# Idle matrix products between attention and experts, and half-tile down products with a bank each, in a one-core AdaLN attention and mixture-of-experts layer

**Profile.** How to read it: one execution, slowest core, us unless ns; L and a number is a source line. 1 busy time by engine, 2 the same in 40 slices (tenths; PEclk the granted TensorE clock), 3 DMA queues, 4 the chain that set the end, 5 groups by cost and what they waited for, 6 DMA issues and landing times.

```text
span 533.2 us, 11163 instructions
## 1 busy us (share of the span) xinstructions
PE 481.3 (90%) x3562; PEld 268.1 (50%) x3562; DVE 376.8 (71%) x1307; ACT 281.4 (53%) x527; POOL 331.9 (62%) x618
## 2 busy tenths in 40 slices
PE   7699998999999999999999999988489999999920
PEld 3234344355455445454554554444348677777720
DVE  3489988689989999999999999733353234333353
ACT  2400576567667677776776766765252434433300
POOL 5330454445757867867867877696418888775560
PEclk9979999899999999999999999999579999999985
DMA  3688968548656456556454340431563366553069
GB/s 91 184 209 219 292 214 221 152 154 226 174 138 195 141 173 192 153 177 181 112 150 137 90 121 11 121 90 58 163 192 104 127 186 179 167 149 107 1 198 313
DMA packets 70929, 83.49 MB, mean 157 GB/s; under 512 B 8330, under 2 KB 59303, under 8 KB 68438
## 3 DMA queue, kind: packets, MB, share of 16 engines
q1 hardware_dynamic: 51894, 59.60, 39.8%
q10 hardware_dynamic: 13856, 15.15, 8.8%
q0 software_dynamic: 5120, 8.04, 4.6%
HBM read 44.79 MB, written 35.80 MB: 151 GB/s over the span
## 4 chain that ended last, share of the span: by engine, by line
PE 55%; DVE 23%; issue 8%; POOL 4%; DMA 4%; ACT 1%; POOLq 0%; SPq 0%; DVEq 0%; ACTq 0%
PE ps L755 10%; PE ps L775 10%; DVE ps L1164 10%; PE ps L628 8%; PE ps L680 8%; PE ps L653 7%; DVE negmax L1164 2%; DVE ln L1130 2%; POOL slots_dram L1637 2%; PE ps L634 2%; DVE negmax L1168 2%; PE ps L728 2%; PE ps L591 1%; PE ps L765 1%; DMA krows<-k_dram 1%
## 5 line engine op out<-in xcount | busy, mean ns | idle before, releaser
L932 ACT ACTIVATE prob<-ps 128x512 f32<-128x512 f32 (+1 forms) x352 | 181.4, 559 | 81.3 <-PE ps L653 70.0
L1164 DVE CUSTOM_DVE_ANT_0 ps<-ps,maskrow 128x512 f32<-128x512 f32 (+1 forms) x256 | 155.5, 635 | 17.8 <-PE ps L628 16.6
L1591 POOL TENSOR_SCALAR_AFFINE_SELECT prob<-prob 128x128 f32<-128x128 f32 (+2 forms) x308 | 104.0, 349 | 75.6 <-ACT prob L932 69.8
L628 PE MATMUL ps<-krows,qrows 72*128 72x128 bf16 (+3 forms) x512 | 131.0, 306 | 8.8 <-DMA krows<-k_dram 4.2
L653 PE MATMUL ps<-qrows,krows 75*128 75x128 bf16 (+3 forms) x512 | 126.7, 300 | 2.7 <-DMA qrows<-mT 2.5
L628 PEld LDWEIGHTS ps<-krows,qrows 72*128 72x128 bf16 x512 | 45.5, 99 | 84.9 <-DVE negmax L1164 47.2
L680 PE MATMUL ps<-prob,vpad 128*32 128x128 f32 (+3 forms) x1024 | 86.0, 444 | 0.0
L986 ACT ACTIVATE qrows<-ps,b_sb 128x512 f32<-128x512 f32 x64 | 43.6, 688 | 75.4 <-PE ps L755 73.8
L1650 POOL DMA_INDIRECT picks_dram<-qrows,dest x64 | 63.2, 987 | 25.9 <-DVE qrows L1392 14.0
L1637 POOL DMA_INDIRECT slots_dram<-rows,index x64 | 65.4, 1022 | 22.0 <-issue 15.7
L1168 DVE TENSOR_REDUCE negmax<-ps 128x2 f32<-128x512 f32 (+1 forms) x96 | 61.2, 681 | 5.0 <-PE ps L634 5.0
(11 more groups left out here) (145 smaller groups left out, 546.4 us busy)
## 6 DMA issues: line engine op xcount, KB each, us to landing
qrows<-q_dram SPq DMA_DIRECT2D x48, 192.0 KB
krows<-k_dram SPq DMA_DIRECT2D x48, 192.0 KB
slots_dram<-empty ACTq DMA_DIRECT2D x32, 258.0 KB, 4.2
krows<-slots_dram SPq DMA_DIRECT2D x16, 516.0 KB, 5.0
vpad<-in_w SPq DMA_DIRECT2D x30, 256.0 KB, 3.2
k_dram<-kpart SPq DMA_DIRECT2D x40, 128.0 KB, 2.0
rows<-modB SPq DMA_DIRECT2D x8, 512.0 KB, 4.3
picks_dram<-zeros ACTq DMA_DIRECT2D x8, 512.0 KB
```

Source lines behind the costliest of these rows:

```text
L628: last = mm(bank[:, i * w:(i + 1) * w], qrows[0:SROWS, b % 2, h, qb * P:(qb + 1) * P], krows[0:SROWS, b % 2, h, 0:w], start=(i == 0), stop ...
L932: fn(prob[:, s % PRING, 0:w], ps[:, TB + ring(s, TRING), 0:w], ACT.Exp, scale=SCALE)\
L1164: nc.vector.tensor_tensor_reduce(ps[:, SB_ + ring(s, SRING), 0:w], ps[:, SB_ + ring(s, SRING), 0:w], maskrow[:, T - w:T], -1.0, -NEG, ALU. ...
L1591: sel_(out=blk, in_=blk, compare_op=ALU.is_ge, fill=0.0, base=0, pattern=[[0, nh], [1, P]], channel_multiplier=-1).then_inc(S["masked"], 1)
```

**Timings so far.**

| | us |
|---|---|
| median of 3 runs | 533.13 |
| lowest and highest of the runs | 530.73, 534.47 |
| the profiled execution, its own time | 534.96 |
| its span in the trace | 533.20 |
| TensorE busy | 481.3 |
| VectorE, ScalarE, GpSimd busy | 376.8, 281.4, 331.9 |
| mean granted TensorE clock, as a share of full speed | 0.957 |

**Computes.**

```python
h = layernorm(x) * (1 + ca) + sa
x = x + ga * attention(h)                # 16 heads of 8, causal softmax
h = layernorm(x) * (1 + cb) + sb
x = x + gb * moe(h)

def moe(x):                              # N = 4096 tokens, E = 8 experts, K = 2, cap = 1024
    topv, topi = top_k(x @ Wr + br, K)
    gates = softmax(topv)
    buf = the first cap tokens of each expert, in the order of the tokens
    h = gelu(x[buf] @ W1 + b1)           # hidden width 512
    out = (h @ W2 + b2) * gate
    final = zeros.at[buf].add(out)
```

**Change tried.** Two things, in one file.

First, `WARM_AT` gets five entries, 32 idle products in all, into bank 4, once the last exponentials are done (L775's first use of that bank comes later in the same queue): 2 behind the last value products, 4 behind `sums_T`, 3 behind `heads_T`, 20 behind `project`, 3 behind `h2_T` (in a step, the named work is issued ahead of the idle products).

Second, tiles 13 and 14 come down in two halves with a bank each (13 in banks 5 and 7, 14 in banks 4 and 6, and tile 15's quarters in 5, 7, 4, 6), with two signals, two bias additions of 128x256 and the gated products behind each half. `cuts(n)` is 4 for tile 15, 2 for tiles 13 and 14, and 1 for the others; `parts_until(n, j)` is the count of `y_mm` or `y_add` once the part that holds quarter j of tile n is done. The three waits ahead of `down(15)` go into `down`, each ahead of the half or quarter that needs it.

```diff
+def cuts(n):
+
+    return NT if n == 2 * E - 1 else 2 if n >= 2 * E - 3 else 1
+
+
+def parts_until(n, j):
+
+    return sum(cuts(i) for i in range(n)) + j * cuts(n) // NT + 1
...
-WARM_AT = []
+WARM_AT = [(3, 2), (8, 4), (13, 3), (25, 20), (40, 3)]
...
-            return (5, 6, 7, 4)[j] if n == 2 * E - 1 else 4 + n % 2
+            return {2 * E - 1: (5, 7, 4, 6), 2 * E - 2: (4, 4, 6, 6), 2 * E - 3: (5, 5, 7, 7)}.get(n, (4 + n % 2,) * NT)[j]
...
                 if n >= 2:
-                    pe.wait_ge(S["y_add"], n - 1)
+                    pe.wait_ge(S["y_add"], parts_until(n - 2, NT - 1))
                 for j in range(NT):
+                    if n == 2 * E - 3 and j == NT // 2:
+                        pe.wait_ge(S["r_carry"], B)
+                    if n == 2 * E - 2 and j == NT // 2:
+                        pe.wait_ge(S["slot_T"], 2 * E)
+                    if n == 2 * E - 1 and j >= NT // 2:
+                        pe.wait_ge(S["y_add"], parts_until(n - 1, 2 * j - NT))
...
-                    if n == 2 * E - 1 or j == NT - 1:
+                    if (j + 1) * cuts(n) % NT == 0:
                         last.then_inc(S["y_mm"], 1)
...
                 if t == 2 * E - 1:
                     up(t)
-                    pe.wait_ge(S["slot_T"], 2 * E)
-                    pe.wait_ge(S["y_add"], 2 * E - 1)
-                    pe.wait_ge(S["r_carry"], B)
                 down(t)
...
-                    act.wait_ge(S["y_mm"], n - 1)
+                    act.wait_ge(S["y_mm"], parts_until(n - 2, NT - 1))
...
-                dve.wait_ge(S["y_mm"], n + j + 1)
+                w = NT // cuts(n)
+                dve.wait_ge(S["y_mm"], parts_until(n, j))
...
-                tt(ysum[:, j], ps[:, down_bank(n, j), j * P:(j + 1) * P], b2_sb[:, TILES[n][0]], ALU.add)\
-                    .then_inc(S["y_add"], 1)
-                dve.wait_ge(S["y_add"], n + j + 1)
+                tt(ysum[:, j:j + w], ps[:, down_bank(n, j), j * P:(j + w) * P].rearrange("p (j c) -> p j c", j=w),
+                   b2_sb[:, TILES[n][0]:TILES[n][0] + 1, :].to_broadcast([P, w, C]), ALU.add).then_inc(S["y_add"], 1)
+                dve.wait_ge(S["y_add"], parts_until(n, j))
...
-                if n == 2 * E - 1:
+                if cuts(n) > 1:
                     dve.wait_ge(S[f"picked{n % 4}"], 16 * NT * (n // 4))
                     for j in range(NT):
-                        add_bias_of(n, j)
+                        if j * cuts(n) % NT == 0:
+                            add_bias_of(n, j)
                         gated(n, j)
                     return
```

**Outcome.** Change in run time: -0.94%.

Over 16 executions each, side by side, the changed kernel takes 528.44 us and the kernel before 532.90 (medians). The ratio is 0.9906, with a 95% interval from 0.9877 to 0.9934: 5.0 us faster, between 3.5 and 6.6. The forecast was 5.7 us, 527.4.

A forecast was written before the change was run, and what follows sets the result against it. TensorE alone bounds 394.80 to 502.86 us, after a chain of single steps at half clock; GpSimd's scatters bound the end. Clock 4.1 plus tail 1.6 gave 5.7 us: median 527.4, 8-in-10 range 525.0 to 531.0.

The forecast's parts named there:

- The products are hidden: Between attention and experts, idle products fit into TensorE's waits at cost 0; the 20 behind the projection leave 0.8 us.
- The terms where the clock holds: At full clock: projection 0.5, layer norm transposes 0.45, logits 0.84, up(0) 2.3; together 4.1 us earlier.
- The first term: Projection at full clock is 0.86 us shorter; GpSimd's last pause lets only 0.5 us count.
- I take the clock to stay at 1.00.: With the waits filled, TensorE works nearly without a break up to the projection and its clock stays full.
- Rival 1: Clock falls again between the 20 products and up(0), costing 2.3 us; gain 3.4, time 529.7 us; chance 0.22.
- The tail: Tile 13 in halves starts the end's twelve scatters 1.66 us earlier; gain 1.6 us, bounds 0 and 1.66.
- the meeting at tile 15: Scatters need tile 15's first quarter at 509.93; it is ready at 510.0, so the gain cannot exceed 1.6 us.
- Rival 2: The 20 products behind the projection run at half clock and delay layer norm transposes; 2.3 us slower, 535.4 us; chance 0.05.
- Its threshold: The burst behind the projection does harm once over 4.69 us, given as 11 of the 20 products at half clock.
- The transposes: Eight transposes before up(0): by the skill's rule they don't count as work, so the clock would fall; trace undecided.
- The half bias: VectorE's bias per half of tiles 13 and 14: 0.42 us, bounds 0.29 and 0.69; 0.15 more per tile, hidden.

The follow-up runs named there:

- halves only: Changed kernel with no idle products between attention and experts (`WARM_AT` empty), tiles 13 and 14 still in halves; ratio to before 0.9996.
- first waits only: Changed kernel with only the 2, 4 and 3 idle products behind value products, sums and heads, without the 20 and last 3; ratio to before 0.9983.
- burst of 40: Changed kernel with 40 idle products behind the projection instead of 20; ratio to before 1.0010.
- rest filled: Changed kernel with 22 products behind the projection, 4 behind the layer norm's transposes and 5 new ones ahead of up(0); ratio to before 0.9874.
- changed again: The changed kernel, same program, run once more on the third chip beside the kernel before; ratio to before 0.9910.
- products only: Kernel before plus the 32 idle products, tiles 13 and 14 whole; ratio to before 0.9985.
- all waits filled: Changed kernel with more idle products ahead of attention's first scores and ahead of the layer norm's transposes, logits and up(0); ratio to before 0.9862.
- the early waits: Changed kernel with 17 more idle products ahead of the first score and 14 instead of 4 ahead of batch 1's first shifted score; ratio to before 0.9931.

**Why the prediction was right, point by point.**

- **Where the time goes.** The two places are TensorE's chain of single steps between attention and experts, and GpSimd's train at the end. Both are confirmed, and nothing is given back in the 108 us between.
- **The products are hidden.** Right: it is 9.12 to 9.15 us to the layer norm's transposes in all kernels with 20 or 22 products, and 9.14 and 9.12 in the two without a burst where the projection ran at full clock (halves only, first waits only). It was 9.83 before; doubling the 20 cost 3.6 us, where 3.7 were expected.
- **The terms where the clock holds.** Forecast 0.5 + 0.45 + 0.84 + 2.3 = 4.1; the pair of profiles has 0.68 + 0.47 + 0.81 + 2.31 = 4.27. The first term was too low, because the deviation starts with the end of the pause and not 0.1 us behind it.
- **"I take the clock to stay at 1.00."** This step was half right. Rival 1 had 0.22 and came in three of six profiles; its price was 1.5 to 1.7 us, not 2.3, because the low stretch takes only a part of up(0). And the worth of the whole part was read from an execution with 17.1 us of half clock in this place, where the halves only, with no product there either, have 13.6 us and up(1) at 21.25. That the profile after agrees with 4.1 is partly luck: it pairs the worse of two executions without products with one of the three in six where the clock held. On the mean of the profiles up(1) moves from 22.0 (before, halves only) to 19.35 (the six): 2.7 us instead of 4.1.
- **The argument against rival 1** was that a wait of 1.41 us at 353.66 left the clock full. That too was one execution. In four of the fourteen profiles (halves only, burst of 40, rest filled, changed again) the clock falls at this same place, in a part that the change does not touch. The changed kernel again, timeline and window of TensorE:

```profile
352.42 1.12 PE L728 MATMUL ps<-ident,ln 128*128 128x128 f32 x4 [1.39 <-DVE ln L1143]
...
353.00:354.00 1.00, 1.00 (x6) 0.50 0.13 44
```

- **The tail.** The forecast was 1.6 us, with the meeting at tile 15 as its limit. The head moved by 1.65. On the mean of the eleven profiles with tile 13 in halves the last scatter starts at 119.4 and lands at 122.05, on that of before and products only at 120.8 and 123.7: 1.4 us by the start, 1.6 by the landing; to the end of the span it is 1.3. The mis-sized term is the way from tile 15's first gating to its scatter, taken as 0.84 us and measured as 1.13, so that the wait at the meeting is 0.3 us longer and not 0.1. In seven of the eleven a part of that is made good behind the meeting: from tile 15's first scatter to its last it is 3.9 to 4.1 us, for 4.16 before. That both tiles' halves are needed was never worked out; those of tile 14 are hardly worth anything.
- **Rival 2, slower by the burst at half clock,** did not come: with nothing in the first waits the clock still held through the burst, in the one profile of that kernel. Its threshold was wrong by its own figures: with 0.215 and 0.43 us per product, 2 of the 20 at half clock already take the burst over 4.69 us, not 11.
- **The transposes.** With the same eight transposes the clock fell in that stretch in three profiles and held in three, so they don't bring it down by themselves. The Trainium skill, page "TensorE: Matmul & The Clock Gate", section "Part 4: PE-mode transpose", says that transposes do not count as work in the way products do, and this spoke for rival 1. No run here puts anything in their place, so whether it is so stays open.
- **The half bias** takes 0.42 us, as estimated, for 0.69 of the whole one, and costs nothing here. The cost per instruction that does not shrink with the tile is what the Trainium skill, page "VectorE: DVE Perf Modes", states in its section on the TRN2 errata; the rows agree.

By the profiles the two parts are worth 2.7 + 1.6 = 4.3 us, or 4.0 counted to the end of the span, and by the measured ratio 5.0 (3.5 to 6.6). The forecast of 5.7 lies in that interval too, which is wide. The run times of the parts do not add up to the whole: products only and halves only give 0.8 and 0.2 us, together 1.0. The gap of 4.0 to the whole lies just outside what the three intervals allow (some 3.5, by my estimate). The stages show nothing that the parts do for each other; whether the gap is chance, the chips or something else stays open.

**What to carry to other kernels.**

A chain of short waits, none over 1.33 us, can cost TensorE its full clock for the stage behind it. Idle products that fit into each wait are free here, and each one past the wait costs its full 0.215 us. Read more than one profile before pricing a stretch of half clock, or before taking from one that a wait is harmless: one unchanged program does both. Fill the last bare wait too, if it costs nothing: a fill that left one was a coin toss here. In a closed train of scatters the readiness of its head counts, as long as the tiles behind are ready in their turn: halve the tile that starts the train first.

**What the runs showed of the hardware.**

The spread of this kernel's times goes with the clock's. Over the 35 executions of before on the first chip, time and half-clock time go together (correlation 0.88, 0.57 us of time per us at half clock); over the 16 of the changed kernel it is 0.85 and 0.48. The lowest and highest half-clock times of before are 31.6 and 54.3 us, of one program. With all waits filled they are 15.7 and 21.0, and the times lie within 2.5 us. That speaks for the clock as a cause of the spread and not only a companion. But the slope is not what a microsecond of half clock costs in every place: 0.20 to 0.49 between attention and experts, and nothing visible for the 6 us of the early waits.
